# Spreading routing weights over expert rows by transfers between SBUF partitions instead of matmuls

**Profiler page.** How to read it: one execution, slowest core, us unless ns; L and a number is a source line. 1 busy time by engine, 2 the same in 40 slices (tenths; PEclk the granted TensorE clock), 3 DMA queues, 4 the chain that set the end, 5 groups by cost and what they waited for, 6 DMA issues and landing times.

```text
span 957.1 us, 12380 instructions
## 1 busy us (share of the span) xinstructions
PE 875.9 (92%) x3936; PEld 710.7 (74%) x3936; DVE 766.5 (80%) x1695; ACT 421.1 (44%) x716; POOL 387.1 (40%) x705
## 2 busy tenths in 40 slices
PE   5367467799999999999999999999999999999998
PEld 4246355688888887888888888888788887888876
DVE  6767847698897988979889798897988979876663
ACT  3273233545454454544545444454444454443431
POOL 8888757642342423434234242343432434110100
PEclk9597877799999999999999999999999999999999
DMA  6855270224353443534435335363353533321302
GB/s 165 186 143 149 68 170 12 45 62 129 74 150 73 127 130 74 151 75 119 132 75 154 93 96 136 70 159 90 96 139 73 152 91 95 98 65 57 87 10 76
DMA packets 74904, 99.22 MB, mean 104 GB/s; under 512 B 44083, under 2 KB 44083, under 8 KB 69840
## 3 DMA queue, kind: packets, MB, share of 16 engines
q1 hardware_dynamic: 49080, 89.01, 35.8%
q0 software_dynamic: 25760, 9.42, 4.8%
HBM read 55.06 MB, written 25.60 MB: 84 GB/s over the span
## 4 chain that ended last, share of the span: by engine, by line
PE 86%; POOL 5%; DVE 5%; issue 3%; DMA 1%; ACT 0%; POOLq 0%; DVEq 0%
PE ps L1471 28%; PE ps L1433 24%; PE ps L1509 23%; PE ps L1502 4%; POOL x_tile L444 2%; PE ps L1528 2%; PE ps L1364 1%; PE ps L1439 1%; PE ps L1517 1%; DVE z_tile L1039 1%; DVE same L867 1%; PE ps L1407 1%; DMA sums<-edge_sums,prior_row 0%; POOL u_tile L530 0%; PE ps L1336 0%
## 5 line engine op out<-in xcount | busy, mean ns | idle before, releaser
L505 POOL TENSOR_TENSOR sc<-st 125x4 f32<-125x4 f32 x40 | 11.0, 275 | 321.6 <-DVE st L1033 196.2
L1509 PE MATMUL ps<-w_lo,h_hi 128*125 128x512 f32 x320 | 126.1, 394 | 0.0
L1509 PE MATMUL ps<-w_hi,h_hi 128*125 128x512 f32 x320 | 126.0, 394 | 0.0
L1509 PE MATMUL ps<-w_hi,h_lo 128*125 128x512 f32 x320 | 125.9, 394 | 0.0
L530 POOL DMA_INDIRECT u_tile<-edge_sums,row_idx x80 | 107.7, 1346 | 35.7 <-issue 35.7
L1096 DVE TENSOR_TENSOR x_tile<-ps,x_tile 125x512 f32<-125x512 f32 x80 | 54.4, 683 | 77.5 <-PE ps L1509 75.3
L1471 PE MATMUL ps<-xT_hi,w_hi 128*128 128x500 f32 x380 | 107.0, 395 | 1.4 <-DVE xT_lo L1077 1.4
L674 ACT ACTIVATE xn_tile<-x_tile,sc 125x512 f32<-125x512 f32 x80 | 58.7, 805 | 101.6 <-POOL sc L556 95.4
L1471 PE MATMUL ps<-xT_hi,w_lo 128*128 128x500 f32 x380 | 102.5, 392 | 0.0
L1471 PE MATMUL ps<-xT_lo,w_hi 128*128 128x500 f32 x380 | 102.1, 390 | 0.0
L711 ACT ACTIVATE h_hi<-hid 128x500 fp32r<-128x500 f32 x80 | 48.5, 625 | 121.4 <-DVE hid L1101 117.6
(11 more groups left out here) (213 smaller groups left out, 1782.8 us busy)
## 6 DMA issues: line engine op xcount, KB each, us to landing
xn_tile<-blocks SPq DMA_DIRECT2D x304, 64.0 KB, 2.0
x_tile<-in_x SPq DMA_DIRECT2D x20, 896.0 KB
z_tile<-blocks SPq DMA_DIRECT2D x272, 64.0 KB
out<-x_tile SPq DMA_DIRECT2D x19, 896.0 KB
edge_sums<-sums SPq DMA_DIRECT2D x4, 672.0 KB
x_tile<-in_x SPq DMA_DIRECT2D x20, 104.0 KB
out<-x_tile SPq DMA_DIRECT2D x19, 104.0 KB
edge_sums<-sums SPq DMA_DIRECT2D x4, 448.0 KB
```

The lines of the kernel that those rows point to most:

```text
L505: tt(t[0:P, 0, :], stats[0:P, :, 1], stats[0:P, :, 4], ALU.add).then_inc(done, 1)
L1509: op = t.matmul(ps[0:P, ffn2_bank(g, j), :], lhs[:, m, j * P:(j + 1) * P], rhs[:, m, :], start=False, stop=m == MC - 1 and n == 2)
```

**Starting point.**

- time, median of 3: 959.53 us
- profiled execution: its own time, its span: 958.81 us, 957.1 us
- busy in the span: TensorE, weight load: 875.9 us (92%), 710.7 us (74%)
- busy: VectorE, ScalarE, GpSimd: 766.5 us (80%), 421.1 us (44%), 387.1 us (40%)
- chain that ended last, by engine: TensorE 86%, GpSimd 5%, VectorE 5%
- granted TensorE clock, mean of the span: 0.955
- hardware DMA queue: share of 16 engines, moved: 35.8%, 89.01 MB

**Reference program.**

```python
x = x + gnn(layernorm(x), edges, W, b)            # relu(segment_sum(norm * (xn @ W.T + b)[row]))
xn = layernorm(x)
probs = softmax(xn @ gate_w.T)                    # 16 experts
top_v, top_i = top_k(probs, 4); top_v = softmax(top_v)
combine = einsum('tk,tke->te', top_v, one_hot(top_i, 16))
routed = sum_e combine[:, e] * (gelu(xn @ re_w1[e] + re_b1[e]) @ re_w2[e] + re_b2[e])
shared = mean_j (gelu(xn @ se_w1[j] + se_b1[j]) @ se_w2[j] + se_b2[j])
x = x + routed + shared
```

**Modification.** Seventeen groups (all but the first and the last two) no longer use the four spreading matmuls. ScalarE makes one copy more of the turned weights, to `logits_f[0:16]`, and SyncE issues four transfers that read four partitions each and write 32 copies of each into `u_tile[:, m, 0:500]`; VectorE's `weigh` waits for these and reads `u_tile` instead of PSUM. The transfers stand in the queue between the load of x and the move of z. Since `u_tile` is now used twice in a group, GpSimd clears and fills it after the group's `weigh`, and after `ln2` instead of before it. Waits on `h_lo_ok` and `weighed` are added or changed to suit.

```diff
--- before.py
+++ after.py
@@ -249,6 +249,8 @@
         comb_turned, h_hi_ok, h_lo_ok = sem("comb_turned"), sem("h_hi_ok"), sem("h_lo_ok")
         spread, weighed = sem("spread"), sem("weighed")
         ffn2_done, out_ready = sem("ffn2_done"), sem("out_ready")
+        comb_copied = sem("comb_copied")
+        weights_in = [sem(f"weights_in{m}") for m in range(MC)]
         GATE = 25
 
 
@@ -264,6 +266,7 @@
             return [4, 2, 3, 4][j] if g == G - 2 else [4, 0, 1, 2][j]
 
         SPREAD = [5, 6]
+        SPREAD_BY_PE = [0, G - 2, G - 1]
         TR = SPREAD
         SMALL = 7
 
@@ -348,6 +351,14 @@
             def move_x(g):
                 sp.wait_ge(x_blocked, J * g)
                 move(x_cols, x_moved)
+
+            def move_weights(g):
+
+                sp.wait_ge(comb_copied, g)
+                sp.wait_ge(z_ready, J * min(g + 4, G))
+                for m in range(MC):
+                    rows = logits_f[m * 128 // F:(m + 1) * 128 // F, :]
+                    sp.dma_start(u_tile[:, m, 0:GN], rows.unsqueeze(1).to_broadcast((128 // F, F, GN))).then_inc(weights_in[m], 16)
 
             def first():
                 sp.wait_ge(w1_clear, 1)
@@ -381,6 +392,8 @@
             def body(g):
                 if 1 <= g and g + XS - 1 < G:
                     load(g + XS - 1)
+                if g not in SPREAD_BY_PE:
+                    move_weights(g)
                 if g + 3 < G:
                     move_z(g + 3)
                 if g + 2 < G:
@@ -577,11 +590,12 @@
             def body(g):
                 if g + 3 < G:
                     ln1(g + 3)
+                if g + 2 < G:
+                    ln2(g + 2)
                 if g + 4 < G:
+                    pool.wait_ge(weighed, J * (g + 1))
                     rows_for(g + 4)
                     fetch(g + 4)
-                if g + 2 < G:
-                    ln2(g + 2)
 
             first()
             for g in range(G):
@@ -754,6 +768,8 @@
 
             def comb_high(g):
                 act.wait_ge(comb_turned, g + 1)
+                if g not in SPREAD_BY_PE:
+                    sc.activation(logits_f[0:E, :], ps[0:E, SMALL, 0:GN], ACT.Copy).then_inc(comb_copied, 1)
                 sc.activation(h_hi[0:CW, MC, :], ps[0:CW, SMALL, 0:GN], ACT.Copy).then_inc(h_hi_ok, 1)
 
             def body(g):
@@ -1097,8 +1113,13 @@
 
             def weigh(g, m):
                 dve.wait_ge(act_done, 6 * g + 3 + m)
-                dve.wait_ge(spread, J * g + m + 1)
-                v.tensor_tensor(hid[:, m, :], ps[:, SPREAD[m % 2], 0:GN], hid[:, m, :], ALU.mult).then_inc(weighed, 1)
+                if g in SPREAD_BY_PE:
+                    dve.wait_ge(spread, J * SPREAD_BY_PE.index(g) + m + 1)
+                    weights = ps[:, SPREAD[m % 2], 0:GN]
+                else:
+                    dve.wait_ge(weights_in[m], 16 * g)
+                    weights = u_tile[:, m, 0:GN]
+                v.tensor_tensor(hid[:, m, :], weights, hid[:, m, :], ALU.mult).then_inc(weighed, 1)
 
             def h_low(g, m):
                 dve.wait_ge(h_hi_ok, 6 * g + 3 + m)
@@ -1498,6 +1519,8 @@
                     pe.wait_ge(x1_done, J * (g + 2) + j)
                 if g == 0 and j == 0:
                     pe.wait_ge(b2_placed, 1)
+                if j == 0 and g not in SPREAD_BY_PE:
+                    pe.wait_ge(h_lo_ok, 6 * g + 2)
                 for n, (lhs, rhs) in enumerate(((h_hi, w2_lo), (h_lo, w2_hi))):
                     t.matmul(ps[0:P, ffn2_bank(g, j), :], lhs[:, MC, j * P:(j + 1) * P], rhs[:, MC, :], start=n == 0, stop=False)
 
@@ -1524,7 +1547,7 @@
                 if m >= 2:
                     pe.wait_ge(weighed, J * g + m - 1)
                 else:
-                    after(pe, weighed, J * (g - 1) + m + 3)
+                    after(pe, weighed, J * g)
                 t.matmul(ps[:, SPREAD[m % 2], 0:GN], expert_of[:, m, :], h_hi[:, MC, :],
                          start=True, stop=True).then_inc(spread, 1)
 
@@ -1550,12 +1573,14 @@
                 turn_comb(g)
                 gnn(g + 2, 0, 1)
                 gnn(g + 2, 1, 0)
-                spread_comb(g, 0)
-                spread_comb(g, 1)
+                if g in SPREAD_BY_PE:
+                    spread_comb(g, 0)
+                    spread_comb(g, 1)
                 gnn(g + 2, 1, 1)
                 gnn(g + 2, 2, 0)
-                spread_comb(g, 2)
-                spread_comb(g, 3)
+                if g in SPREAD_BY_PE:
+                    spread_comb(g, 2)
+                    spread_comb(g, 3)
                 gnn(g + 2, 2, 1)
                 gnn(g + 2, 3, 0)
                 gnn(g + 2, 3, 1)
```

**Predicted.** TensorE was taken as the bound: 0.9 us saved a group, but late transfers make each of 17 groups grow by 4 to 10 us net, +70 to +175 us in all. The middle gave 1085 us, range 943 to 1300.

**After the run.** New time over old: 1.5168, so slower.

The changed kernel takes 1454.72 us (median of 4, 1453.19 to 1456.15) against 959.03 us for the kernel before beside it. The ratio is 1.5168, with a 95% interval of 1.5142 to 1.5194, so it is slower by 495.7 us. This lies outside the forecast range of 943 to 1300 us; the direction was forecast, the size was not.

The account below looks back on a forecast made before the run.

Parts of the forecast that it names:

- TensorE as the bound: Around 480 us, where the change acts, the chain of waits stays on TensorE through the whole group.
- the saving: Four spreading matmuls fewer in each of 17 groups: 0.45 us per two, 0.9 us a group, 15.3 us in all.
- The room of about 1 us: Last low parts end at 486.5; TensorE wants them at 488.4, or 487.5 after the saving: about 1 us hidden.
- The time of a transfer: Four engines serve each 256 KB transfer, 32 rows each at 0.09 to 0.14 us: 2.9 to 4.4 us.
- the forecast's sum: Fourth landing at 489 to 495, low parts 3.3 us later; group grows 4 to 10 us, total +70 to +175.
- the fast pace: A DMA engine takes 0.09 us for a 2 KB row, at the best rate of 352 GB/s.
- The case named and given too little weight: Four source partitions deliver an eighth of what 32 do: transfer over 8 us, time past 1300; no chance of its own.
- The way to the other side: Sixteen engines at 352 GB/s land four transfers within 3 us behind 477.7; waits fit, 944 us; faster overall 0.28.

**Why the prediction was right in its direction and wrong in its size.**

**The main cause.** Each new transfer reads four neighbouring SBUF partitions, and these give 26 to 28 GB/s together, whether four of the DMA engines or nearly all sixteen read them at a time. So the four transfers of a group took 36.5 us, where transfers from all 128 partitions, issued ahead of the load of x, had landed, by estimate, about 5 us after the copy that they read (2.5 us of issues and 2.5 us to a landing), and TensorE stood waiting behind them. With the same amount of bytes read from all 128 partitions, all else equal, the kernel took 980.3 us instead of 1454.7: 474.4 of the 495.7 us are the source's. Most of that is the place of the four rows: with them four partitions apart, and still four engines, it took 1066.2 us. The remaining 85.9 us lie between that and 128 partitions, which sixteen engines read; those two were not taken apart. The rest of the account is closed as well:

| step | time, us | difference |
|---|---|---|
| kernel before | 959.0 | |
| spreading matmuls out, no transfers | 944.9 | -14.1 |
| transfers from 128 partitions, ahead of the load of x | 944.8 | -0.1 |
| the same behind the load of x | 980.3 | +35.6 |
| transfers from four neighbouring partitions (the change) | 1454.7 | +474.4 |

**TensorE as the bound, and the saving: right, a little too large.** The forecast took 0.45 us for two spreading matmuls, 0.9 us a group and 15.3 us in all. With the matmuls out and no transfers the kernel was 13.9 us faster than the kernel before beside it, 0.82 us a group.

**The room of about 1 us: right in kind.** The forecast held that VectorE could be about 1 us late before TensorE stands. With transfers from 128 partitions, issued ahead of the load of x, that landed in 2.5 us from issue nothing was lost; with the same transfers behind that load, where they landed in 6.0 us, the kernel lost 35.6 us, 2.1 us a group. The room itself was not measured.

**The time of a transfer: the step that failed.** The forecast shared a transfer among four engines and gave each the pace of an engine in other work, 0.09 to 0.14 us for a row of 2 KB. Measured: 0.30 us, 9.6 us for a transfer instead of 2.9 to 4.4. The four engines were right: while only the new transfers ran, the busy share was 0.24 of sixteen. The pace was wrong. The 0.14 us came from moves whose source was 32 partitions wide. The 0.09 us came from a peak of 352 GB/s at 469 to 470 us, and that stretch was not one of these moves at all: SyncE had issued the store of x at 466.5 us, and the moves only from 476.8 us on.

```profile
466.46 1.04 SPq L334 DMA_DIRECT2D out<-x_tile  x2
```

```profile
476.76 11.26 SPq L341 DMA_DIRECT2D z_tile<-blocks  x16
```

With the four rows of a transfer laid four partitions apart, the pace of the forecast came true (landings 2.8 us apart, 0.09 us a row), though the time did so only in part: the forecast's sum gives about 1030 us for the fast pace, and 1066.2 were measured. That this is near the 1085 is luck; the granted clock, 0.92 against 0.955, may be a part of the 36 us, which was not tested. With rows 32 apart landings were 4.6 us apart, and the time was 1208.0 us. Four engines were at work in all three layouts, with 26, 50 and 97 GB/s. So four neighbours share one way out of SBUF, rows 4m, 4m+32, 4m+64 and 4m+96 have two, rows m, m+4, m+8 and m+12 have four, and each gives about 25 GB/s. The Trainium skill, page "SBUF — State Buffer", section "Door 1: The DMA port swizzle (why `[64,N]` ≈ `[32,N]`)", states this pattern and about 27 GB/s for a port; the three layouts here agree in the number of ways, with 26, 50 and 97 GB/s.

**Number of engines against number of ways.** Cutting each transfer into one for each source row brought the engines' busy share to 0.91 while the first four rows were read, and the rate only to 28 GB/s; the time was 1384.9 us. Here a busy DMA engine was one that waited for its source.

**The case named and given too little weight.** The prediction did say that a transfer would take over 8 us, and the time pass 1300 us, if four partitions deliver an eighth of what 32 do. That was the case that came. It was put outside the range though nothing in the trace spoke against it: the only rows of copies between partitions were those with 32 source partitions. The arithmetic for it was at hand: 0.96 MB in 36.8% of 11 us is 237 GB/s, an eighth of it 30 GB/s, 8.6 us for a transfer (9.6 measured), and four of them, one behind another, are 35 us in a place with 1 us of room.

**The way to the other side.** It was said that sixteen engines at 352 GB/s would give 944 us. Reading from 128 partitions alone gave 980.3 us, since the transfers were on the DMA engines behind 1 MB of x and landed in 6.0 us; it took the better place in the queue as well, and then they landed in 2.5 us and the time was 944.8.

**The clock.** In the kernel before TensorE ran at the full 2.4 GHz level around this point (granted clock 1.00). In the changed kernel it stood for 13 us twice in a group (13.18 and 13.36 us), and the granted clock was 0.50, the 1.2 GHz level, from 683 to 688 us. The first six products behind the wait then took 2.92 us, where twelve took 2.78 before. That is a consequence of the wait and about 1.5 us of the 28.9 us that a group grew.

**What to carry to other kernels.**

Before a copy between partitions replaces a cheap matmul, count the partitions it reads, and above all which ones: the bytes of the output divided by what those few partitions give is the time, and neither idle DMA engines nor a larger number of transfers shorten it much. The kernels whose transfers read all 128 partitions leave the spreading of the weights out, so they price the source and are no replacement; with four rows on four ways the kernel was still slower than with the matmuls (1066.2 against 959.0 us). Put the rate of a transfer down only from rows whose source is as narrow. And where a transfer must land within a few microseconds, look at what was issued just ahead of it in the same queue; here the order of two issues was worth 35.6 us.

**What the runs showed of the hardware that was not expected.**

- Four neighbouring SBUF partitions gave 26 GB/s read by four DMA engines, and 28 GB/s read by the sixteen at a busy share of 0.91. A busy DMA engine may be one that waits.
- Four source rows 32 partitions apart gave 50 GB/s where four rows 4 apart gave 97: landings 4.6 us apart against 2.8 us.
- The issue of the new transfers slowed as well: 0.6 us for each of the first two, 4.50 us for the third, and the sixteen moves behind them took 31.7 us to issue instead of 11.3 us.
- Four transfers of 250 KB from 128 partitions, a group, each landing 2.5 us (median) from its issue, cost nothing that could be measured (944.75 us with them, 944.89 us without).
